# Mixture-of-experts layer: up weights read from fixed buffers filled by DMA inside SBUF

**Profile.** How to read it: one execution, slowest core, us unless ns; L and a number is a source line. 1 busy time by engine, 2 the same in 40 slices (tenths; PEclk the granted TensorE clock), 3 DMA queues, 4 the chain that set the end, 5 groups by cost and what they waited for, 6 DMA issues and landing times. The chain is left out here.

```text
span 961.0 us, 19638 instructions
## 1 busy us (share of the span) xinstructions
PE 834.8 (87%) x5787; PEld 347.9 (36%) x5787; DVE 640.5 (67%) x1258; ACT 439.4 (46%) x906; POOL 290.3 (30%) x211
## 2 busy tenths in 40 slices
PE   2577774999999999999999999999995756999996
PEld 1344430222222222222222222222223546888885
DVE  4769836877777777777777777777713773555553
ACT  1557650355555555555555555555560113434332
POOL 1012234132423324233242342432422402323322
PEclk9779995799999999999999999999997857999998
DMA  8458522211111111111111211211004422122110
GB/s 316 159 170 272 171 89 66 56 51 51 46 37 53 50 51 36 45 52 35 57 44 31 67 36 32 67 33 51 28 28 127 139 45 56 45 66 67 52 54 13
DMA packets 53823, 70.65 MB, mean 74 GB/s; under 512 B 11020, under 2 KB 46800, under 8 KB 51600
## 3 DMA queue, kind: packets, MB, share of 16 engines
q1 hardware_dynamic: 40080, 45.10, 15.3%
q10 hardware_dynamic: 10752, 16.78, 5.5%
q0 software_dynamic: 2944, 8.14, 3.0%
HBM read 55.24 MB, written 15.61 MB: 74 GB/s over the span
## 5 line engine op out<-in xcount | busy, mean ns | idle before, releaser
L747 DVE TENSOR_REDUCE max_part<-ps_m 128x1 f32<-128x512 f32 x512 | 331.8, 683 | 107.4 <-PE ps_m L623 105.6
L730 ACT ACTIVATE p_ring<-ps_e 128x512 f32<-128x512 f32 x512 | 281.5, 595 | 264.3 <-PE ps_e L677 264.2
L623 PE MATMUL ps_m<-k_st,q_st 96*128 (+1 forms) x512 | 203.3, 398 | 31.1 <-DVE max_part L747 17.2
L607 POOL TENSOR_SCALAR stage<-stage 128x1024 f32<-128x1024 f32 x32 | 88.6, 2769 | 357.0 <-DMA stage<-in_W 357.0
L677 PE MATMUL ps_e<-q_st,k_st 98*128 98x512 f16 x512 | 196.1, 387 | 0.0
L644 PE MATMUL ps_o<-p_ring,v_head 128*32 128x512 f32 x1024 | 136.4, 605 | 0.0
L653 PE MATMUL ps_d<-p_ring,ones_b 128*32 128x512 f32 x1024 | 136.3, 604 | 0.0
L677 PEld LDWEIGHTS ps_e<-q_st,k_st 98*128 (+1 forms) x512 | 49.0, 97 | 218.0 <-issue 100.4
L1281 ACT ACTIVATE hid<-ps_h,b_b 128x128 f32<-128x128 f32 x184 | 52.5, 369 | 86.5 <-DVE b_b L1299 52.1
L623 PEld LDWEIGHTS ps_m<-k_st,q_st 96*128 96x128 f16 x512 | 50.4, 99 | 90.3 <-DVE max_part L747 55.0
L1220 PE MATMUL ps_h<-th,w1h 128*128 128x128 f16 x368 | 60.9, 229 | 5.0 <-DVE tl L1293 3.3
(11 more groups left out here) (191 smaller groups left out, 1003.4 us busy)
## 6 DMA issues: line engine op xcount, KB each, us to landing
adj_b<-in_adj SPq DMA_DIRECT2D x16, 1024.0 KB, 5.2
stage<-in_W ACTq DMA_DIRECT2D x32, 512.0 KB, 3.4
k_st<-kh_scratch SPq DMA_DIRECT2D x24, 128.0 KB, 2.4
q_st<-qh_scratch SPq DMA_DIRECT2D x96, 32.0 KB, 1.7
x_all<-in_x SPq DMA_DIRECT2D x4, 512.0 KB, 6.1
hx_scratch<-x_b SPq DMA_DIRECT2D x16, 128.0 KB, 3.8
xn_scratch<-xn_b SPq DMA_DIRECT2D x16, 128.0 KB, 1.7
qh_scratch<-qk SPq DMA_DIRECT2D x16, 128.0 KB, 1.9
```

The source lines that it names most:

```text
L607: nc.gpsimd.tensor_scalar(raw, raw, WS, None, ALU.mult).then_inc(w_step, 1)
L623: nc.tensor.matmul(ps_m[j % 2][:, :], q_st[0:QW, c, (j // NG) * P:(j // NG + 1) * P], k_st[0:QW, par, (j % NG) * GW:(j % NG + 1) * GW].rea ...
L730: nc.scalar.activation(p_ring[:, j % PR, :], ps_e[j % 2][:, :], ACT.Exp, scale=SCALE / MS).then_inc(probs_ready, 1)
L747: nc.vector.tensor_reduce(max_part[:, i:i + 1], ps_m[i % 2][:, :], AX.X, ALU.max).then_inc(piece_max[i % 2], 1)
```

**Starting point.**

| what | value |
|---|---|
| median of 3 runs | 966.76 us (961.49 to 967.75) |
| profiled execution, own time | 962.77 us |
| profiled execution, span | 961.0 us |
| first up matmul of the experts stage | 798.4 us |
| TensorE / VectorE / ScalarE busy, share of the span | 87% / 67% / 46% |
| mean length of an up matmul / a down matmul | about 225 ns / 272 ns |
| gather of a slot's tokens, issue to landing, median of 23 | 3.5 us |
| scatter of a slot's outputs, issue to landing, median of 23 | 2.6 us |
| load of 1024 KB (adj_b), issue to landing, median of 16 | 5.2 us |

**Computes.**

```python
E, D, FF = 8, 256, 1024
idx = jnp.argmax(probs, axis=-1)
gw = jnp.max(probs, axis=-1)
hid = jax.nn.gelu(jnp.einsum('nd,edf->enf', t, W1) + b1[:, None, :])
out_all = jnp.einsum('enf,efd->end', hid, W2) + b2[:, None, :]
onehot = jax.nn.one_hot(idx, E, dtype=t.dtype)
out = jnp.einsum('ne,end->nd', onehot, out_all) * gw[:, None]
```

**Patch.** A new SyncE program walks the same slots. For each it computes the expert's number and copies that expert's up weights, high and low part (512 KB each, 4 KB a partition), by two DMAs inside SBUF into one of two fixed buffers, once the up matmuls of two slots earlier are done. TensorE waits for the two copies at the start of a slot and reads the up weights from the fixed buffers. The down weights keep their computed addresses.

```diff
--- before.py
+++ after.py
@@ -1161,12 +1161,14 @@
         tok = sb("tok", [P, AHEAD, ROW])
         th, tl = sb("th", [P, 2, KC * P], F16), sb("tl", [P, 2, KC * P], F16)
         b1_b = sb("b1_b", [P, 2, FC])
+        w1_b = {w: sb(w + "_b", [P, 2, KC, FF], F16) for w in ("w1h", "w1l")}
         hid = sb("hid", [P, FC, P])
         hid16 = [sb("hid_h", [P, KEPT, FC * P], F16), sb("hid_l", [P, KEPT, FC * P], F16)]
         y_b, out_b = sb("y_b_d", [P, D]), sb("out_b", [P, 2, D])
         ps_t = ps("ps_t")
         ps_y, ps_h = [ps("ps_y0"), ps("ps_y1")], [ps("ps_h0"), ps("ps_h1")]
         tok_in, scattered = [sem(f"tok_in{n}") for n in range(AHEAD)], [sem("scattered0"), sem("scattered1")]
+        w1_in = [sem("w1_in0"), sem("w1_in1")]
         turned, th_ready, tl_ready = sem("turned"), sem("th_ready"), sem("tl_ready")
         up_done, b1_ready, gelu_done = sem("up_done"), sem("b1_ready"), sem("gelu_done")
         hid_hi, hid_split, down_done = sem("hid_hi"), sem("hid_split"), sem("down_done")
@@ -1178,6 +1180,17 @@
             if s % PACK == 0:
                 pack = eng.value_load(packed_e[0:1, s // PACK:s // PACK + 1], min_val=0, max_val=E ** PACK - 1)
             return pack, (pack // E ** (s % PACK)) % E
+
+        @block.sync
+        def _(sp):
+            pack = None
+            for s in range(SLOTS):
+                pack, e = experts(sp, s, pack)
+                if s >= 2:
+                    sp.wait_ge(up_done, (s - 2) * 2 + 2)
+                for w in ("w1h", "w1l"):
+                    sp.dma_start(w1_b[w][:, s % 2, :, :],
+                                 T[w][:, bass.ds(e, 1), :, :].rearrange("p a c f -> p (a c) f")).then_inc(w1_in[s % 2], 16)
 
         @block.gpsimd
         def _(pool):
@@ -1215,10 +1228,10 @@
                     last = nc.tensor.transpose(ps_t[:, kc * P:(kc + 1) * P], tok[:, s % AHEAD, kc * P:(kc + 1) * P], ident[:, :])
                 last.then_inc(turned, 1)
 
-            def up(s, e, f, kc, w, x):
+            def up(s, f, kc, w, x):
                 first, last = (w, kc) == ("w1h", 0) and x is th, (w, kc) == ("w1l", KC - 1)
                 return nc.tensor.matmul(ps_h[f // HALF][:, (f % HALF) * P:(f % HALF + 1) * P],
-                                        T[w][:, bass.ds(e, 1), kc, f * P:(f + 1) * P].rearrange("p a f -> p (a f)"),
+                                        w1_b[w][:, s % 2, kc, f * P:(f + 1) * P],
                                         x[:, s % 2, kc * P:(kc + 1) * P], start=first, stop=last)
 
             def down(s, e, n):
@@ -1230,10 +1243,11 @@
             UP = [(f, kc, w, x) for f in range(FC) for w, x in (("w1h", th), ("w1h", tl), ("w1l", th)) for kc in range(KC)]
             PER = len(UP) // (3 * FC)
 
-            def step(s, e, old_e):
+            def step(s, old_e):
                 for half in range(2):
                     if s < SLOTS:
                         if half == 0:
+                            pe.wait_ge(w1_in[s % 2], 32 * (s // 2 + 1))
                             pe.wait_ge(th_ready, s + 1)
                             pe.wait_ge(tl_ready, s + 1)
                         if s:
@@ -1244,7 +1258,7 @@
                             pe.wait_ge(y_ready, s - 3)
                     if s < SLOTS:
                         for f, kc, w, x in UP[half * PER * 3 * HALF:(half + 1) * PER * 3 * HALF]:
-                            last_up = up(s, e, f, kc, w, x)
+                            last_up = up(s, f, kc, w, x)
                         last_up.then_inc(up_done, 1)
                     if s + 1 < SLOTS and half == 0:
                         turn_tokens(s + 1)
@@ -1260,7 +1274,7 @@
                 if s < SLOTS:
                     pack, e = experts(pe, s, pack)
                     of_slot.append(e)
-                step(s, of_slot[s] if s < SLOTS else None, of_slot[s - 2] if s >= 2 else None)
+                step(s, of_slot[s - 2] if s >= 2 else None)
 
         @block.scalar
         def _(act):
```

**Forecast.** TensorE was taken to set the pace in the experts stage. 967 - 11.5 (shorter slots) + 1.5 (first slot's copy) = 957, put at 956 us if the gathers fare well; no range, but a slower case of 982 us.

**Outcome.** Change in run time: -1.6%.

The changed kernel takes 950.69 us (median of 4 runs, 948.14 to 952.79) where the kernel before takes 966.59 us (median of 4, 961.49 to 967.75): a ratio of 0.9844 with a 95% interval of 0.9801 to 0.9888, so it is faster by 1.1 to 2.0%. The profiled execution took 949.88 us, its span is 948.2 us.

A forecast was written before the change was run, and what follows sets the result against it.

The forecast's parts named there:

- the sequencer's address work: Experts stage, up matmuls: TensorE's sequencer computes a weight address for each; fixed addresses save 0.93 us a slot, about 19 us.
- a half which follows down matmuls starts with a lead: Up matmuls after down work: the first 12 take 0.68 us, 57 ns each, until the sequencer's lead is used up.
- the first slot waits for its own copy: Start of the experts stage: the first slot must wait for its weight copy, 1 to 2 us lost.
- the gathers' slack: Token gather lands at 876.8, needed at 878.3; slots 0.93 us shorter, with its start 1 us into the chain, nearly use that.
- The term that was mis-sized: Each slot: copies add 0.7 us to a gather's landing, so slots near 5.9 to 6.0 us, 11.5 us saved.
- the price of the copies: DMA in each slot: copies add 1 MB, about 3.6 us at 290 GB/s; with gathers and scatters some 90% use, so queueing.
- The way to a slower kernel: Copies inside SBUF at 180 GB/s: copy plus gathers take 7.2 us a slot, 15 us more, 982 us; no chance given.

**Why the prediction was right, with one term too large.**

The main cause of the measured gain is that TensorE's program no longer holds register instructions between its up matmuls. The kernel before had 32 a slot (16 of 46 ns, 16 of 32 ns), 156 ns for every six up matmuls, and six took 0.50 us instead of 0.34 wherever the sequencer had no lead. With fixed addresses a slot on TensorE takes 5.52 us instead of 6.52. Fixed addresses into the large arrays, with no copies at all, gave the same 5.52 us and 945.4 us in all; copies made but not read gave 6.55 us a slot and 969.9 us (965.6 before); and with addresses still in registers, but 4 register instructions a slot instead of 32, 24 up matmuls took 1.34 us as after the change, and the kernel 950.8 us. That leaves neither the place of the weights nor the register operand as a cause.

Point by point:

- That the sequencer's address work was the loss, and its size, 0.93 us a slot and 19 us in all: right in kind and in size. One slot of before and one of after differ by 6.52 - 5.52 = 1.00 us, but that slot of before was longer than most; the median slot at full clock, taken from its transposes to the next ones, went from 6.43 us to 5.53 where nothing waited for a gather (six token buffers). In that kernel the 22 slots between the first and the last transposes took 121.5 us instead of 140.3, 18.8 less; with fixed addresses and no copies they took 121.8, 18.5 less. The trace of before already held the price: the sequencer's own rows on that line, 2 x 46 + 2 x 32 ns for six matmuls. Before the result I inferred it from start times only, and took it as one address for every up matmul, where there are 32 register instructions for 48 of them.
- That a half which follows down matmuls starts with a lead: it held for one half of a slot only. The other follows 12 down matmuls as well, but at the change of slot the sequencer's lead was 0.2 us and not 0.4, and the half was slow from its first matmul.
- That the first slot waits for its own copy, 1 to 2 us lost: the size came out at 1.5 us (expert numbers to first transposes 6.9 us after, 5.4 before), the wait did not. The transposes waited for the first gather, which landed 5.3 us after its issue instead of 3.8, beside four copies issued at the same time, and the wait for the first up matmul after it ended with the split of the tokens. That the number fits is luck.
- That the gathers' slack is used up by the shorter slots: right in kind, and now seen as a wait. After the change five slots waited 3.4 us together for their gather; with 4 register instructions a slot and no copies it was still 2.2 us; with six token buffers it was nothing. The account of the slack was short of a part. The prediction took one slot's gain, 0.93 us, off a slack of 1.5. But from the end of a slot's down matmuls to the transposes that need the gather there are a first half of up matmuls and a whole slot: 1.99 + 6.52 = 8.51 us before and 1.34 + 5.52 = 6.86 after. That is 1.65 us less, more than the slack, without any copies.
- The term that was mis-sized is what the gathers and the copies give back in each slot. I took 0.7 us more to a gather's landing, and from it slots of 5.9 to 6.0 us. The median landing went from 3.5 to 3.7 us, 0.2 us more, waits showed in only five slots, and the mean slot between first and last transposes was 127.0 / 22 = 5.77 us (140.3 / 22 = 6.38 before). That is 0.6 us saved a slot, 13.3 us over the 22. The stage starts 1.5 us later, and what follows the last transposes is 1.2 us shorter (23.0 us instead of 24.2), which gives the 13.0 us by which the stage is shorter (169.9 to 156.9 us).
- Behind the mis-sized term stands the price of the copies. I put full use of the DMA engines at 290 GB/s, a rate read from gathers and scatters alone, and expected some 90% use. With the copies they carry 234 GB/s at a share of 0.67, which would be 350 GB/s at full use, so about a third of their time stays free. The Trainium skill, in "DMA: Bandwidth & Descriptors", section "Where 436 GB/s comes from", puts transfers inside SBUF under a ceiling of 435 GB/s and those to and from HBM under a lower one; the copies' own rate here, from what they add in the stretch from 860 to 880 us to the kernel that makes them and doesn't read them (218 - 61 = 157 GB/s for 0.61 - 0.21 = 0.40 of the engines' time), is 390 GB/s, which agrees.
- The way to a slower kernel, copies inside SBUF at 180 GB/s that outlast a slot: did not come about, by the same numbers.

The predicted time was 956 us, the measured one 950.7. The median difference of 15.9 us is larger than the 13.0 us by which the stage is shorter in the profiles; the stages ahead of it vary by several us between executions, and the remaining 3 us are within the interval of the ratio. What the copies still cost can only be estimated: fixed addresses without copies took 945.4 us, 5 us less than the changed kernel, and the stage took 150.1 us in its profile against 155.3 and 156.9; but the ratios to the kernel before, 0.982 and 0.9844, have intervals that overlap.

**What to carry to other kernels.**

Where short matmuls (here 128 columns, 56 ns apart) take their weights from an address computed at run time, count the register instructions between them in the sequencer's rows: when their time and the matmuls' issue no longer fit under the matmuls' own time, each adds its full length, and copying the operand once into a fixed buffer takes it away. Few address registers for many matmuls did so too, though here only with seven eighths of the weights left out. Longer matmuls (here 256 columns, 109 ns apart) hid the same instructions: in the kernel after, 8 of 46 and 8 of 32 ns for 24 down matmuls left their pace as it was. When the bound engine gets faster, look for the loop of buffers whose slack is smaller than the gain over the whole loop: here a ring of five token buffers had 1.5 us of slack over a stretch that spans a slot and the first half of the up matmuls, and that stretch became 1.65 us shorter.

**What the runs showed of the hardware.**

- A fused register operation took 46 ns and a single one 32 ns on TensorE's sequencer, and the up matmuls slowed by the sum of them: 0.16 us for six, where the sum is 0.156.
- After 12 down matmuls TensorE ran 12 up matmuls at full pace before the register instructions showed, where the sequencer's first register instruction for them began 0.4 us ahead of the first matmul. At the change of slot, also after 12 down matmuls, it began 0.2 us ahead and took 147 ns, and no matmul ran at full pace.
- At the lower clock (1.2 GHz, granted clock 0.50 from 798 to 802 us in the kernel before and from 800 to 804 us after) the register instructions cost nothing: six up matmuls took 0.64 us both before and after, more than the 0.50 us that the sequencer's pace made of them at full clock. The Trainium skill, in "Advanced Engine Details and Errata", section "Clock Domains", says that TensorE's sequencer is not behind the gate of the array's clock; the same 46 and 32 ns at either clock, and the loss that appears only at the upper one, agree.
- Copies inside SBUF of 4 KB a partition ran at an equivalent of 390 GB/s of the DMA engines' time and lengthened the median gather beside them by only 0.2 us (3.5 to 3.7). The scatters' median landing went from 2.6 to 3.3 us with the copies in short slots, but stayed at 2.6 us with the copies in slots of 6.55 us.
